# Routing rebuilt, and the last four attention tiles taken through projection, norm and router together

## What was changed

The tile loop ends with tile 27; the last four tiles go through transposes, projection, norm and router together, in 512- and 1024-element operations (ScalarE takes the copies out of PSUM). The constants of the routing are loaded and prepared during attention. Softmax factors of the routing are taken behind the first list. The running count over tiles is accumulated by 33 f16 matmuls in place of a scan on VectorE. The one-hot factors of the lists are made by 128 VectorE operations of one tile each, with a column as scalar, and no longer by GpSimd and ScalarE.

```diff
+# attention, behind the last body (PE; the other engines follow it)
+for t in range(QUAD):
+    for k in range(KD):
+        mm = nc.tensor.transpose(ps4[0][:, t, k * P:(k + 1) * P], AT[:, (B - 1) % 2, QUAD + t, k * P:(k + 1) * P], idn[:])
+for t in range(QUAD):
+    pe.wait_ge(e_at, t // 2 + 1)
+    for k in range(KD):
+        mm = nc.tensor.matmul(ps4[1][:, t, :], aT4[:, t, k * P:(k + 1) * P], wog[:, B - 1, k, :], start=(k == 0), stop=(k == KD - 1))
...
+# VectorE
+nc.vector.tensor_tensor(h24, xn4, modB[:, B - 1, 1:2, :].to_broadcast([P, QUAD, D]), ALU.mult).then_inc(e_h2, 1)
+nc.vector.tensor_tensor(h24, h24, modB[:, B - 1, 0:1, :].to_broadcast([P, QUAD, D]), ALU.add).then_inc(e_h2, 1)
...
+nc.vector.tensor_copy(LG[:, LAST:NT, :], psL4)
 # experts
-sp.dma_start(bel[:], below).then_inc(s_in, 16)
-sp.dma_start(cnt[:], counts).then_inc(s_in, 16)
-sp.dma_start(eye[:], ident).then_inc(s_in, 16)
-sp.dma_start(gbB[:], m6[:, :, GB, :].to_broadcast([P, B, D])).then_inc(s_in, 16)
+sp.dma_start(gbB[:], m6[:, :, GB, :].to_broadcast([P, B, D])).then_inc(s_gb, 16)
-dve.wait_ge(s_in, 64)
 for n in range(2):
     ... (largest, its one-hot hot[:, n])
-    ... (five operations for tmp, keep and dif; three for lg2)
+    ... (one for lg2; the five moved behind the first list)
-for n in range(2):
-    mm = nc.tensor.matmul(psR[:, n, :, :]..., bel[:, n, :], both[:]..., start=True, stop=True)
+nc.tensor.matmul(psR[:, 0:NT + 1, :], K.bel16[:, 0, :], both[:], start=True, stop=False, skip_group_check=True)
+for t in range(NT):
+    mm = nc.tensor.matmul(psR[:, t + 1:NT + 1, :], K.bel16[:, 1, :], both[:, t:t + 1, :].to_broadcast([P, NT - t, E]),
+                          start=False, stop=(t == NT - 1), skip_group_check=True)
-    ... (copies and a five-step scan on VectorE)
 for c in range(LISTS):
-    nc.vector.tensor_tensor(istile[:, c % 2, :, :], tileb..., upto..., ALU.is_equal).then_inc(l_tile, 1)
-    nc.vector.tensor_tensor(isrow[:, c % 2, :, :], placeb..., upto..., ALU.is_equal).then_inc(l_row, 1)
+    for k in range(LIST):
+        nc.vector.tensor_scalar(isrow[:, c % 2, k, :], K.upto16[:], placeb[:, n, t:t + 1], None, ALU.is_equal)
+        ins = nc.vector.tensor_scalar(token[:, c % 2, k, :], K.upto16[:, 0:TILES_B], tileb[:, n, t:t + 1],
+                                      K.token16[:, g:g + 1], ALU.is_equal, ALU.mult)
+    ins.then_inc(l_row, 1)
-    nc.scalar.activation(token[:, c % 2, :, 1, :], istile[:, c % 2, :, :], ACT.Identity, ...)
-    nc.gpsimd.tensor_tensor(token[:, c % 2, :, 0, :], istile[:, c % 2, :, :], upto..., ALU.mult)
...
+# ScalarE, behind high_x(0, 0)
+act.wait_ge(r_dif, 1)
+nc.scalar.activation(dif[:], dif[:], ACT.Exp).then_inc(r_exp, 1)
...
+                    if p == 1 and isinstance(i, int) and i == 0:
+                        factors()
```

More of the change, by code:

```diff
@@ L32 @@
 STARTS = TPB + 2
+LAST = NT - QUAD
 LN_EPS = 1e-5
@@ L48 @@
 LISTS = 2 * NT // LIST
+GC = 16
+GROUP = 2 * NT // GC
 ROUND = 1.5 * 2.0 ** 23
@@ L53, with __init__, sb @@
 SA, CA, GA, SB, CB, GB = range(6)
+class Constants:
+    def __init__(self, nc, ctx):
+        def sb(name, shape, dt=F32):
+            return ctx.enter_context(nc.sbuf_tensor(name, shape, dt))
+        self.idn = sb("idn", [P, P])
+        self.bel = sb("bel", [P, 2, P])
+        self.cnt = sb("cnt", [P, 64 + P + 1])
+        self.bel16 = sb("bel16", [P, 2, P], F16)
+        self.upto16 = sb("upto16", [P, P], F16)
+        self.token16 = sb("token16", [P, GC])
+        self.group = sb("group", [P, GROUP])
+        self.front = sb("front", [P, E, E])
+        self.both = sb("both", [P, NT + 1, E], F16)
 def adaln(nc, x, qkv_wT, qkv_b, out_wT, out_b, cT, wmod, gate_w, w1, w2, w3, ident, ident16, rope, below, counts, out):
@@ L65, in adaln, with attention @@
         LG = whole.enter_context(nc.sbuf_tensor("LG", [P, NT, E], F32))
-        attention(nc, x, qkv_wT, qkv_b, out_wT, out_b, cT, wmod, gate_w, ident, ident16, rope, mod_dram, x1_dram, h2_dram, sum_dram, LG)
-        experts(nc, w1, w2, w3, ident, below, counts, mod_dram, x1_dram, h2_dram, sum_dram, mult_dram, LG, out)
-def attention(nc, x, qkv_wT, qkv_b, out_wT, out_b, cT, wmod, gate_w, ident, ident16, rope, mod_dram, x1_dram, h2_dram, sum_dram, LG):
+        K = Constants(nc, whole)
+        attention(nc, x, qkv_wT, qkv_b, out_wT, out_b, cT, wmod, gate_w, ident, ident16, rope, below, counts, mod_dram, x1_dram, h2_dram, sum_dram, LG, K)
+        experts(nc, w1, w2, w3, mod_dram, x1_dram, h2_dram, sum_dram, mult_dram, LG, K, out)
+def attention(nc, x, qkv_wT, qkv_b, out_wT, out_b, cT, wmod, gate_w, ident, ident16, rope, below, counts, mod_dram, x1_dram, h2_dram, sum_dram, LG, K):
     with ExitStack() as ctx:
@@ L78, in attention @@
         modB = sb("modB", [P, B, 2, D])
-        idn = sb("idn", [P, P])
+        idn = K.idn
         idn16 = sb("idn16", [P, P], F16)
@@ L121, in attention @@
         rsC = sb("rsC", [P, 2, 1])
+        bn4 = sb("bn4", [P, QUAD, 6])
+        df4 = sb("df4", [P, QUAD, 3])
+        mv4 = sb("mv4", [P, QUAD, 2])
+        ve4 = sb("ve4", [P, QUAD])
+        rs4 = sb("rs4", [P, QUAD])
         xnC = sb("xnC", [P, D])
@@ L147, in attention @@
         s_late = sem("s_late")
+        s_count = sem("s_count")
         s_ct = sem("s_ct")
@@ L208, in attention @@
         zero_st = sem("zero_st")
+        e_x = sem("e_x")
+        e_at_ps = sem("e_at_ps")
+        e_at = sem("e_at")
+        e_proj = sem("e_proj")
+        e_xg = sem("e_xg")
+        e_x1 = sem("e_x1")
+        e_step = sem("e_step")
+        e_pool = sem("e_pool")
+        e_rstd = sem("e_rstd")
+        e_xn = sem("e_xn")
+        e_h2 = sem("e_h2")
+        e_h2T_ps = sem("e_h2T_ps")
+        e_h2T = sem("e_h2T")
+        e_lg_ps = sem("e_lg_ps")
+        e_st = sem("e_st")
         c_h2T_ps = sem("c_h2T_ps")
@@ L231, in __init__ @@
                 self.norm = tile(b - BACK - 1)
-        ALL = [Body(b) for b in range(BODIES + BACK + 1)]
+        ALL = [Body(b) for b in range(BODIES + 1)]
+        x4, aT4, x14, xn4, h24, h2T4, xg4 = (EX[:, i, :].rearrange("p (t d) -> p t d", t=QUAD) for i in range(7))
+        ps4 = [psS[i][:].rearrange("p h (t d) -> p (h t) d", t=2) for i in range(2)]
+        psL4 = psO[0][:, 0:QUAD * E].rearrange("p (t e) -> p t e", t=QUAD)
         class Start:
@@ L293, in _ @@
             sp.dma_start(gw[:], gate_w.rearrange("(k p) e -> p k e", p=P)).then_inc(s_late, 16)
+            sp.dma_start(K.bel[:], below).then_inc(s_count, 16)
+            sp.dma_start(K.cnt[:], counts).then_inc(s_count, 16)
             def reload(t):
@@ L317, in _ @@
                     sp.wait_ge(zero_set, 1)
+                if w.b == BODIES:
+                    sp.wait_ge(b_pv, BODIES * GROUPS)
+                    sp.dma_start(x4, x_v[:, LAST:NT, :]).then_inc(e_x, 16)
                 if 1 <= w.b <= B:
@@ L325, in _ @@
                     sp.wait_ge(c_xg, w.add + 1)
-                    if w.add + 2 < NT:
+                    if w.add + 2 < LAST:
                         sp.dma_start(xC[:, w.add % 2, :], x_v[:, w.add + 2, :]).then_inc(s_xC[w.add % 2], 16)
@@ L331, in _ @@
                     reload(w.ln)
+            sp.wait_ge(c_h2, 2 * LAST)
+            sp.dma_start(h2_v[:, LAST - 1, :], h2[:, (LAST - 1) % 2, :]).then_inc(h2_st[(LAST - 1) % 2], 16)
+            sp.wait_ge(e_x1, 2)
+            sp.dma_start(x1_v[:, LAST:NT, :], x14).then_inc(e_st, 16)
+            sp.wait_ge(e_h2, 2)
+            sp.dma_start(h2_v[:, LAST:NT, :], h24).then_inc(e_st, 16)
             for u in range(2):
-                sp.wait_ge(x1_st[u], 16 * NT // 2)
-                sp.wait_ge(h2_st[u], 16 * NT // 2)
+                sp.wait_ge(x1_st[u], 16 * LAST // 2)
+                sp.wait_ge(h2_st[u], 16 * LAST // 2)
+            sp.wait_ge(e_st, 32)
             sp.wait_ge(zero_st, 16 * B)
@@ L398, in _ @@
                 body(w)
+                if w.b == BODIES - TPB:
+                    act.wait_ge(s_count, 32)
+                    place = K.cnt[:, 64 + P:64 + P + 1]
+                    nc.scalar.copy(K.bel16[:], K.bel[:])
+                    nc.scalar.copy(K.upto16[:], K.cnt[:, 64:64 + P])
+                    nc.scalar.activation(K.token16[:], K.cnt[:, 64:64 + GC], ACT.Identity, bias=place, scale=float(P))
+                    nc.scalar.mul(K.group[:], K.cnt[:, 64:64 + GROUP], float(GC * P))
+            for h in range(2):
+                act.wait_ge(e_at_ps, h + 1)
+                nc.scalar.copy(aT4[:, 2 * h:2 * h + 2, :], ps4[0][:, 2 * h:2 * h + 2, :]).then_inc(e_at, 1)
+            for h in range(2):
+                act.wait_ge(e_h2T_ps, h + 1)
+                nc.scalar.copy(h2T4[:, 2 * h:2 * h + 2, :], ps4[0][:, 2 * h:2 * h + 2, :]).then_inc(e_h2T, 1)
         @block.gpsimd
@@ L483, in _ @@
                 body(w)
+                if w.b == BODIES:
+                    nc.gpsimd.memset(K.both[:, NT, :], 0.0)
+            pool.wait_ge(e_x, 16)
```

(185 more changed lines are left out.)

27 lines of the change are left out of this document (4 added, 23 removed).

## The program it belongs to

```python
h = layernorm(x) * (1 + ca) + sa
x = x + ga * attention(h)                 # ends with out @ out_w.T + out_b
h = layernorm(x) * (1 + cb) + sb          # 4096 tokens x 256
logits = h @ gate_w                       # [4096, 8], the router
mult, sel = routing(logits)               # the two largest of 8, and a masked softmax for each
w = sum(mult[:, :, None] * (sel[:, :, None] == arange(8)), axis=1)
out = einsum('etf,efh,te->th', silu(h @ w1) * (h @ w3), w2, w)
x = x + gb * out
```

## Where the time went without the edit

| what | value |
|---|---|
| time, median of three runs | 1496.0 us (1495.24 to 1496.35) |
| the profiled execution, own time | 1496.8 us |
| its span | 1494.8 us |
| TensorE / VectorE / ScalarE busy in the span | 88% / 66% / 66% |
| granted TensorE clock in 719 to 756 us | 0.56 |
| granted TensorE clock in 756 to 783 us | 0.50 |
| TensorE / VectorE busy in 756 to 783 us | 2.05 / 22.70 us |

### Its profile

One profiled execution on the slowest core, in us unless ns is written; L12 is line 12 of the kernel. 1 busy time (PEld: TensorE's weight loads), 2 busy tenths in 40 slices (PEclk: granted clock), 3 DMA queues, 4 the chain that ended last, 5 costly groups with the idle time before them and its releaser, 6 DMA issues. The chain is left out here.

```text
span 1494.8 us, 32388 instructions
## 1 busy us (share of the span) xinstructions
PE 1321.5 (88%) x12328; PEld 880.8 (59%) x12328; DVE 982.8 (66%) x1791; ACT 984.8 (66%) x1150; POOL 839.2 (56%) x768
## 2 busy tenths in 40 slices
PE   5669999999999999999612999999999999999990
PEld 3323344444444443333301888888888888888880
DVE  4865676666666664222467777777877877877865
ACT  2568787777787778999102667676676676666650
POOL 3646567777767774111406266566566666666631
PEclk9779999999999999999655999999999999999995
DMA  3003100000000000000128377677677667667716
GB/s 112 19 5 114 65 23 30 26 23 29 30 26 30 23 19 23 28 25 26 46 81 296 110 246 228 203 246 232 200 237 242 207 221 246 212 219 245 220 34 225
DMA packets 118901, 182.04 MB, mean 122 GB/s; under 512 B 11972, under 2 KB 94916, under 8 KB 118808
## 3 DMA queue, kind: packets, MB, share of 16 engines
q1 hardware_dynamic: 101304, 162.05, 31.5%
q0 software_dynamic: 17504, 18.71, 6.2%
HBM read 155.50 MB, written 27.05 MB: 122 GB/s over the span
## 5 line engine op out<-in xcount | busy, mean ns | idle before, releaser
L393 ACT ACTIVATE EX<-psS 128x1024 f32<-128x1024 f32 x512 | 501.9, 1025 | 117.4 <-PE psS L789 113.9
L1475 PE MATMUL psG<-xh,wh 128*128 128x256 f16 x1248 | 341.1, 273 | 3.7 <-issue 2.3
L1475 PE MATMUL psG<-xh,wl 128*128 128x256 f16 x1248 | 341.2, 273 | 0.0
L1475 PE MATMUL psG<-xl,wh 128*128 128x256 f16 x1248 | 341.1, 273 | 0.0
L817 PE MATMUL psO<-EX,V 128*17 128x256 f32 x4096 | 272.4, 384 | 0.0
L1351 DVE SCALAR_TENSOR_TENSOR wl<-wf,wh 128x2048 f16<-128x2048 f32 x117 | 266.8, 2281 | 0.0
L1132 ACT ACTIVATE wh<-wf 128x2048 f16<-128x2048 f32 x117 | 223.8, 1914 | 0.0
L789 PE MATMUL psS<-QT,KT 64*128 64x512 f16 x1024 | 194.9, 390 | 12.9 <-ACT EX L393 5.9
L1156 ACT ACTIVATE sg<-psG 128x512 f32<-128x512 f32 x156 | 93.1, 597 | 166.9 <-PE psG L1475 166.9
L1459 PE MATMUL psY<-wh,hh 128*128 128x256 f16 x624 | 170.9, 274 | 3.0 <-ACT yr L1145 2.3
L1459 PE MATMUL psY<-wh,hl 128*128 128x256 f16 x624 | 170.9, 274 | 0.0
(11 more groups left out here) (197 smaller groups left out, 1916.4 us busy)
## 6 DMA issues: line engine op xcount, KB each, us to landing
wf<-w SPq DMA_DIRECT2D x117, 1024.0 KB, 7.1
xA<-x SPq DMA_DIRECT2D x32, 128.0 KB, 2.0
xC<-x SPq DMA_DIRECT2D x32, 128.0 KB, 2.2
sum_dram<-zero SPq DMA_DIRECT2D x4, 1024.0 KB, 4.7
x_dram<-x SPq DMA_DIRECT2D x32, 128.0 KB, 1.7
h_dram<-h SPq DMA_DIRECT2D x32, 128.0 KB, 1.7
X<-x_dram SPq DMA_DIRECT2D x1, 4096.0 KB, 14.7
wf<-sum_dram SPq DMA_DIRECT2D x8, 512.0 KB, 8.9
```

Of the source, the lines that this page charges most:

```text
L393: nc.scalar.activation(EX[:, n % EXN, :], psS[n % 2][:].rearrange("p h q -> p (h q)"), ACT.Exp, scale=SCALE).then_inc(b_exp, 1)
L1475: mm = nc.tensor.matmul(psG[p % 2][:, g, n, :], (wh, wl)[a][:, u, n, k * F + f * P:k * F + (f + 1) * P], (xh, xl)[b][:, u, k, :], start=(k ...
```

## Forecast, written ahead of the run

It took one dependent chain, mostly on VectorE, as the bound, with no engine full. Terms 9 + 5 + 7 + 0.5 + 7 + 1 - 0.3 - 2.5 gave about 27 us saved, so 1469 us, 8 times in 10 between 1461 and 1478.

## Measured

New time over old: 0.9863, so faster.

The changed kernel takes 1475.4 us (median of four runs, 1474.35 to 1475.78) against 1495.7 us before: a ratio of 0.9863, 95% interval 0.9846 to 0.988, 20.3 us faster.

A forecast was written before the change was run, and what follows sets the result against it.

The forecast's parts named there:

- One dependent chain sets the time there: From the end of attention to the first expert block, dependent steps mostly on VectorE set the time; what leaves them is saved.
- no engine full: Where the change acts, between attention and the first expert block, no engine is full; TensorE runs at half clock.
- Attention end: Last attention rows to last logits: four tiles together pay waits between engines once, 24 us in place of 33, 9 saved.
- The load wait: VectorE's 5.9 us wait for the last of four constant loads before the routing goes away, 5 us saved.
- The way to the counts: Routing start to block counts, 17.7 us before: twelve linked operations, 5.5 us, and 33 small matmuls, 5 us; 7 saved.
- The lists: List building on VectorE, 23.3 us before: 128 small operations likeliest take 16 us, 7 saved, plus 1 without GpSimd's factor.
- Given back: Keep, dif, exponential and table load before the first silu, and the factors in block 0, lose an allowed 2.5 us.
- the end of the list: Behind the list's comparisons: wider operations there lose 0.3 us.

## Looking back

### Why the time ended above the forecast, and the main cause

**The main cause of the outcome is a shorter chain between attention and experts, above all the joint round of the last four tiles.** With the old rounds of single tiles alone put back the kernel took 1487.6 us in place of 1475.4, 12.1 of the 20.3 us, and its trace has 10.7 of them in the end of the attention. The rest is told by the traces and not by a run of its own: 5.5 us because VectorE no longer waits for constants between the two blocks, and 8.6 us because the way to the block counts has fewer linked operations; about 5 us were given back further on.

**One dependent chain sets the time there: right; no engine full: not in the lists.** From the first comparison of the lists to the end of the sums VectorE was busy nearly all the time (23.57 of the 24 us from 753 to 777) and no other compute engine was near full. Of the 25.3 us cut ahead of the lists 24.4 reached the first expert matmul, counted from the last attention rows. The DMA engines were full in the same stretch (share 1.06), but VectorE took up the first weights 0.14 us behind the first entries of the list (781.04 and 780.90 us), as before the change (0.15 us).

**Attention end, 9 us forecast: 10.55 in the trace.** The mechanism was as told: the waits between engines are paid once. The forecast took the projections at half clock, 4 x 2.05 us; they took 5.40 us, because TensorE was at full clock for the last 2 us of them (granted 0.91 in 722 to 723 us and 1.00 in 723 to 724).

**The load wait, 5 us forecast: 5.5.** VectorE's idle time ahead of its first routing operation fell from 5.86 us, ended by a DMA, to 0.30 us. With the old attention end put back, but the loads early, the routing still began 0.48 us behind the last logits.

**The way to the counts, 7 us forecast: 8.6.** The 33 matmuls took 3.6 us (743.19 to 746.75), and not the estimated 5.

**The lists, 8 us forecast: nothing, and this is the step that failed.** The prediction took 0.1 to 0.2 us for each of the 128 small operations, likeliest 16 us in all, from a `tensor_scalar` that took 294 ns on 256 elements with constants. The new operations read per-partition columns as scalars: they follow each other after 0.16 us (128 elements, one column) and 0.21 us (78 elements, two columns), 23.7 us in all. A second column given to the first of the two, with an operation to use it, raised its duration from 239 to 310 ns, put the next operation 0.06 us later, and made the kernel 3.8 us longer. The profile before had the warning: the `tensor_scalar` of the norm, also 256 f32 elements but with two columns, took 415 ns, 121 more than with constants:

```profile
L636 DVE TENSOR_SCALAR xnC<-x,mvC,rsC 128x256 f32<-128x256 f32 x4 | 1.7, 415 | 0.0
```

From the first comparison to the end of the last, VectorE takes 24.0 us where it took 22.1 (the 23.3 us of busy time that the forecast started from overlap at their ends); the 1.6 us by which the operation behind the sums follows sooner (0.80 us after the last comparison in place of 2.43) nearly pay for it. With the wide comparisons put back the kernel took 1474.3 us, no more than with the small ones.

**Of the small operations' time a good part does not depend on the elements.** The Trainium skill, in "Vector Engine (DVE) Microarchitecture Reference", section 5.2 "Measured stream behaviour on trn2", gives about 75 ns per instruction after queue overlap beside the time per column. This trace agrees: two 8-element operations without a wait between them start 0.07 us apart (747.95 and 748.02). By that page 128 instructions have 9.6 us of it whatever they hold, an estimate.

**Given back, 2.5 us forecast: 4.2 us.** The mechanism was named, the size was too small: the operations of the softmax factors that the change moved behind the first list (`keep`, `dif`, the exponential and the table load) moved the first silu of the first expert block, block 0, from 4.6 to 6.3 us behind block 0's first matmul, and the factors stood 2.5 us ahead of the weights of block 1, so that block 1's first matmul came 19.3 us behind block 0's and not 15.1. The 2.5 us were an allowance and no sum; the two parts in the trace are 1.7 us at the silu and 2.5 us at the factors. With the same operations in the 8.4 us in which VectorE waits for the first gathered rows, block 1 came after 15.1 us again and the kernel took 1471.1 us.

**The sum.** The terms of the forecast add up to 26.7 us, and 20.3 were measured. Forecast and not won were 8.2 us on the lists, 1.7 in block 0 and 0.4 between them (the end of the list and the way to the first expert matmul); the other terms won 3.9 more than forecast. The time, 1475.4, lies in the range of 1461 to 1478, and that is partly luck: without these 3.9 us it would have been about 1479.

**What stays open.** In the trace before, the attention's main loop starts at 94.60 us; after, and in the four kernels with one part changed, at 92.07 to 93.52. Four of these five kernels have the same attention, and differ by up to 1.45 us. With one trace of the kernel before it can't be said whether the change does that; the sum of the parts meets the measured difference without it, but not to better than such differences.

### What to carry to other kernels

Where a chain of dependent small steps separates two stages, take the tiles that are left through together and load the constants of the second stage in the first: here 24.4 of the 25.3 us cut from the chain reached the stage behind it. Work that is deferred off such a chain must go into a named idle stretch; put at the head of the next busy stage it can cost nearly all that was saved, as here 4.2 us of about 4.6 (an estimate: ten linked operations of 0.46 us between starts). Before many tiles' comparisons on VectorE are split into one operation per tile, take their price from a row with the same kind of scalars, since a second column read as a scalar had a price of its own here.

### What the runs showed of the hardware

- A second column scalar, with the operation that uses it, cost VectorE about 0.06 us per operation of 128 f16 elements in time between starts, and 0.07 in duration (239 to 310 ns).
- With the wide comparisons put back, the one of 624 elements took 0.81 us when it ran alone and 1.83 in each later round, when GpSimd's product of the token factors (2.14 us) was under way at its start; it ended about 0.7 us behind GpSimd. The comparison of 1024 elements took 1.21 to 1.22 us in all eight rounds; it started 0.16 us ahead of GpSimd's product, and no round has it without GpSimd. In the changed kernel a `tensor_scalar` of the norm with one tensor and two columns as inputs (line 846) took 2.22 us in place of 0.41: it started 0.28 us behind a GpSimd product of 2.35 us and ended 0.15 us behind it. So in these rows the VectorE operation that started second ended only behind GpSimd. The Trainium skill, "GPSIMD Engine Reference", section 8 "Key points", says that GpSimd shares its SBUF interfaces with VectorE, and that there is contention with VectorE instructions in a 2-port performance mode or with two SBUF inputs. The comparison of 624 elements, which has two SBUF inputs, agrees with that; the one of 1024, which was under way first, shows no lengthening (1.19 ns per element against 1.30 in the 624 that ran alone, an estimate from these durations).
- TensorE's clock fell, rose and fell again within the joint round. Windows of 4 us of the changed kernel (length, then busy us and count of PE, PEld, DVE, ACT and POOL, granted clock, DMA share, GB/s), under them those of before at about the same distance from the last attention rows, and last the projections of the kernel with the softmax factors moved into the wait:

```profile
718.00:722.00 4.00, 3.76 (x13) 2.87 (x12) 1.93 (x1) 1.07 (x2) 3.22 (x3) 0.60 0.00 0
722.00:726.00 4.00, 2.36 (x12) 1.84 (x10) 3.16 (x9) 0.00 (x0) 0.00 (x0) 0.98 0.14 47
726.00:730.00 4.00, 0.58 (x4) 0.52 (x4) 2.85 (x9) 0.00 (x0) 1.22 (x2) 0.88 0.35 117
730.00:734.00 4.00, 2.22 (x10) 2.00 (x11) 1.77 (x3) 0.80 (x2) 0.00 (x0) 0.50 0.33 114
```

```profile
721.00:725.00 4.00, 1.94 (x8) 1.14 (x8) 2.22 (x10) 0.00 (x0) 1.92 (x4) 0.76 0.30 95
725.00:729.00 4.00, 3.13 (x10) 2.20 (x10) 0.92 (x3) 0.00 (x0) 2.40 (x4) 0.50 0.05 16
729.00:733.00 4.00, 2.28 (x9) 1.41 (x8) 2.21 (x10) 0.00 (x0) 1.43 (x3) 0.50 0.26 85
```

```profile
719.00:723.00 4.00, 3.76 (x22) 3.19 (x21) 3.05 (x4) 1.07 (x2) 3.54 (x3) 1.00 0.00 1
```

Before, TensorE was at 1.2 GHz from about 724 us on. After, it fell to 1.2 GHz at about 719 us (granted 0.50 from 719 to 722 us). While it ran the four projections in one go, up to 724.14 us, it rose again; it was granted 0.98 and 0.88 of 2.4 GHz in the windows up to 730 us, and fell to 1.2 GHz at about 729 us, late in a window in which it was busy 0.58 of 4 us. In the kernel with the softmax factors moved, whose attention is the same, the clock stayed at 2.4 GHz through the projections: they took 3.72 us in place of 5.40, and the joint round 21.2 us in place of 22.85. So the three microseconds at half clock cost this round about 1.7 us.
